# Query halves of half batches 4 to 7: transposed by DMA from SBUF to SBUF in place of TensorE and an eviction

### What does this kernel compute?

```python
Q = split_heads(layernorm(x)) * 32 ** -0.5           # queries from x
K, V = split_heads(ctx[..., :256]), split_heads(ctx[..., 256:])
logits = Q @ K.T + b + -1e30 * (1.0 - mask)
x = x + tanh(g_xattn) * merge_heads(softmax(logits) @ V)
n = layernorm(x)
h = silu(n @ w_gate.T / 127) * (n @ w_up.T / 127)
x = x + tanh(g_ffn) * (h @ w_down.T / 127)
```

### What was edited?

For half batches 4 to 7 the `q_stack` steps are taken out of the list. In their place a `q_turn` step stands right behind the `dup` step: SyncE waits for the doubling copy and issues two transposing DMAs, one for each 128 queries, from `q_parts` straight into `q_stacks` (128 x 1024 f16 each). The row maxima of these half batches wait for both. Half batches 0 to 3 are left as they were.

```diff
+Q_BY_DMA = 4
...
-    queries = lambda h: [("q_stack", h // 2, 2 * (h % 2) + i) for i in range(2)]
+    queries = lambda h: [("q_stack", h // 2, 2 * (h % 2) + i) if h < Q_BY_DMA else None for i in range(2)]
...
         put(("dup", r + 2), when=queued)
+        put(("q_turn", r + 2), when=queued and r + 2 >= Q_BY_DMA)
...
-        put(q[0], when=queued)
+        put(q[0], when=queued and r + 2 < Q_BY_DMA)
...
-        put(q[1], when=queued)
+        put(q[1], when=queued and r + 2 < Q_BY_DMA)
...
+        q_turned = {r: sem(f"q_turned{r}") for r in range(Q_BY_DMA, R)}
...
+                    if kind == "q_turn":
+
+                        r = step[1]
+                        sp.wait_ge(q_doubled, r + 1)
+                        for t in range(2):
+                            qt = 2 * (r % 2) + t
+                            sp.dma_start_transpose(
+                                q_stacks[:, r // 2, :, qt * P:(qt + 1) * P],
+                                q_parts[:, r % NLB, t * NH:(t + 1) * NH, :, :, :].rearrange("p h a l d -> p (h a l d)")
+                            ).then_inc(q_turned[r], 16)
...
-                            pe.wait_ge(*plan.emptied(("q_stack", b, qt)))
+                            if 2 * b + qt // 2 < Q_BY_DMA:
+                                pe.wait_ge(*plan.emptied(("q_stack", b, qt)))
+                            else:
+                                pe.wait_ge(q_turned[2 * b + qt // 2], 32)
```

More of the change, by code:

```diff
@@ L560, in run @@
                     kind = step[0].removeprefix(WIDE)
-                    if kind == "load":
+                    if kind == "q_turn":
[7 more added lines that the diff above has]
+                            ).then_inc(q_turned[r], 16)
+                    elif kind == "load":
                         b = step[1]
```

### Where does the old version spend its time?

The page is one execution under the profiler, slowest core; times in us unless marked ns, Lnnn a source line. Parts: engine busy times, 40 slices in busy tenths (PEclk is TensorE's granted clock), DMA queues, the critical chain, the costliest instruction groups (busy, mean ns, idle before and its releaser), DMA issues.

```text
span 161.3 us, 4203 instructions
## 1 busy us (share of the span) xinstructions
PE 139.9 (87%) x1459; PEld 106.6 (66%) x1459; DVE 122.9 (76%) x348; ACT 102.8 (64%) x215; POOL 91.1 (56%) x139
## 2 busy tenths in 40 slices
PE   0768689958796999999999999999999998899970
PEld 0245557735476787968796879687877857676850
DVE  4887899999997878997899689557944856775731
ACT  4327689967556786767675777666767645466530
POOL 6343360542854694689465946644675578784530
PEclk9999999999999999999999999999999999999998
DMA  4699900000000000010002000100020010010022
GB/s 111 195 358 380 326 4 0 6 0 0 0 4 0 6 0 0 6 65 0 4 0 69 2 0 4 65 6 0 0 69 0 0 65 6 0 65 4 0 71 73
DMA packets 7257, 7.92 MB, mean 49 GB/s; under 512 B 816, under 2 KB 6464, under 8 KB 7232
## 3 DMA queue, kind: packets, MB, share of 16 engines
q1 hardware_dynamic: 7056, 7.34, 13.7%
q10 hardware_dynamic: 176, 0.27, 0.6%
HBM read 5.51 MB, written 2.10 MB: 47 GB/s over the span
## 4 chain that ended last, share of the span: by engine, by line
PE 65%; DVE 21%; issue 6%; POOL 2%; DMA 2%; ACT 2%; POOLq 0%; DVEq 0%; ACTq 0%
PE ps L1305 21%; PE ps L1327 10%; PE ps L1123 4%; PE ps L1237 4%; DVE neg_max L991 4%; PE ps L1243 4%; PE ps L1214 3%; PE ps L1216 3%; PE ps L1184 3%; PE ps L1187 3%; PE ps L1257 3%; PE ps L1277 2%; DVE stats L883 2%; DVE gated L1040 2%; DMA x_sb<-in_x_dram 2%
## 5 line engine op out<-in xcount | busy, mean ns | idle before, releaser
L1305 PE MATMUL ps<-n_t,w_gu_t 128*128 128x256 f16 x384 | 49.9, 273 | 1.1 <-DVE h L1051 0.9
L1305 PEld LDWEIGHTS ps<-n_t,w_gu_t 128*128 128x128 f16 x384 | 36.2, 98 | 10.7 <-ACT n_t L786 2.5
L667 POOL TENSOR_TENSOR h<-h 128x256 f16<-128x256 f32 x48 | 32.2, 672 | 16.8 <-ACT h L804 16.2
L795 ACT ACTIVATE tanh_h<-ps 128x256 f32<-128x256 f32 x48 | 18.4, 384 | 17.4 <-PE ps L1305 17.3
L1327 PE MATMUL ps<-w_d_t,h 128*128 128x256 f16 x192 | 28.3, 272 | 0.8 <-DVE x_sb L862 0.4
L991 DVE TENSOR_REDUCE neg_max<-ps 128x4 f32<-128x512 f32 x32 | 21.5, 686 | 8.3 <-PE ps L1187 7.9
L1040 DVE SCALAR_TENSOR_TENSOR gated<-tanh_h,ps 128x256 f32<-128x256 f32 x48 | 19.8, 412 | 6.7 <-ACT tanh_h L795 6.7
L621 POOL TENSOR_TENSOR rstd<-var_eps,neg_half 128x2 f32<-128x2 f32 x16 | 11.1, 697 | 21.8 <-DVE var_eps L890 21.7
L804 ACT ACTIVATE h<-h 128x256 f16<-128x256 f32 x48 | 20.0, 417 | 5.2 <-DVE h L1051 5.1
L748 ACT ACTIVATE probs<-ps,key_bias 128x512 f32<-128x512 f32 x32 | 22.0, 686 | 0.4 <-PE ps L1216 0.4
L1051 DVE SCALAR_TENSOR_TENSOR h<-ps,gated 128x256 f32<-128x256 f32 x48 | 20.4, 424 | 1.7
(11 more groups left out here) (97 smaller groups left out, 221.9 us busy)
## 6 DMA issues: line engine op xcount, KB each, us to landing
x_sb<-in_x_dram SPq DMA_DIRECT2D x8, 256.0 KB, 8.6
out_dram<-x_sb SPq DMA_DIRECT2D x8, 256.0 KB, 2.1
kv<-in_ctx_dram SPq DMA_DIRECT2D x3, 256.0 KB, 8.3
w_raw<-in_L_ffn_w_gate_dram SPq DMA_DIRECT2D x1, 768.0 KB, 6.8
w_raw<-in_L_ffn_w_up_dram SPq DMA_DIRECT2D x1, 768.0 KB, 8.5
w_raw<-in_L_ffn_w_down_dram SPq DMA_DIRECT2D x1, 768.0 KB, 8.4
kv<-in_ctx_dram ACTq DMA_DIRECT2D x1, 256.0 KB, 3.9
mask_raw<-in_mask_BxS_ik_dram ACTq DMA_DIRECT2D x1, 8.0 KB, 2.3
```

Source lines behind the costliest of these rows:

```text
L667: pool.tensor_tensor(h16[:, r % 2, m, 1, :], h32[:, n % NHB, :], h16[:, r % 2, m, 0, :], ALU.subtract).then_inc(h_low, 1)
L1305: ins = pe.matmul(dst, lhs, rhs, start=(w == 0 and (k, l) == terms[0]), stop=(k, l) == terms[-1], skip_group_check=True)
```

### How fast was the old version?

| | |
|---|---|
| median of 3 runs | 163.39 us (163.21 to 163.62) |
| the profiled execution | 163.07 us, span 161.3 us |
| TensorE busy | 139.9 us (87%) |
| VectorE busy | 122.9 us (76%) |
| ScalarE busy | 102.8 us (64%) |
| GpSimd busy | 91.1 us (56%) |
| share of TensorE in the chain that ended last | 65% |
| query transposes by TensorE (L1123) | 128 in 16 groups of 8 |
| their evictions by ScalarE (L710) | 15, 15.4 us, 1027 ns each |
| granted TensorE clock, mean | 0.996 |

### What was predicted before the run?

TensorE was taken to bound the kernel from 52 to about 116 us; removing eight transpose groups saves 3.8 us on the chain, 3.2 us surviving, with no wait for the DMAs, giving 160.2 us, range 159.0 to 168.0 us.

### Did it help?

Run time went down by 1.1%.

| | before | changed |
|---|---|---|
| median | 163.31 us (163.21 to 163.62, 4 runs) | 161.62 us (160.66 to 162.10, 4 runs) |
| ratio | | 0.9886, 95% interval 0.9837 to 0.9935 |
| the profiled execution, its span | 163.07, 161.3 us | 160.66, 158.9 us |

A forecast was written before the change was run, and what follows sets the result against it.

The forecast's parts named there:

- TensorE bounds the kernel from 52 us on, and what is taken from it shortens the time: From 52 to about 116 us TensorE is busy in all of each 16 us stretch; VectorE has 13.71, ScalarE 11.66 us.
- 3.8 us on the chain, of which 3.2 us survive: Eight removed groups of query transposes on the last-ending chain: 0.62 + 7 x 0.45 = 3.8 us, 3.2 us expected to survive.
- The discount for VectorE, 0.6 us: Part of the 3.8 us lost because VectorE is nearly full and its row maxima sometimes arrive later than TensorE wants.
- The two transposes take 4.2 us, TensorE has 5.0 us, it never waits: After the doubling copy, two DMAs run like successive 2.1 us stores, 4.2 us; about 5.0 us are left before the reading matmul.
- The rival named ahead: Transposes take 8 us; TensorE stands about 3 us before four half batches' row maxima, near 171 us; slower by over 0.3%: 0.38.

The follow-up runs named there:

- the later ten: The changed kernel run again with no edit, beside the experiments on the same chip: 162.13 us (161.22 to 163.66, 10 runs), ratio 0.9955 to the kernel before.
- the three faster kernels beside it: Changed kernel without transposing DMAs, 158.96 us; with them issued but old transposed queries read, 159.67 us; with one semaphore per transpose, 158.45 us.

### Why was the prediction right in direction and only half came?

The measured time, 161.62 us, lies in the range, and the change is faster. The expected saving was 3.2 us and 1.7 us was measured. The main cause of the missing part is one wait: TensorE stands for the second transposing DMA of half batch 5, and that costs 2.0 us of the stretch between the first row maxima of half batches 4 and 5 (16.95 us, against 14.96 us when the transposes are left out or when nobody reads them). A second profile of the same kernel shows 2.15 us. With the one wait for both transposes split in two, one for each, all transposes still in place, the kernel took 158.45 us, as fast as the 158.96 us with no transposes at all. Two errors of the forecast partly cancel, which is luck: TensorE's relief was worth 4.0 us and not 3.2, and the wait that was put at nothing took 2.0 to 2.15 us of it.

- **"TensorE bounds the kernel from 52 us on, and what is taken from it shortens the time": right.** With the transposes left out and nothing in their place the kernel took 158.96 us against 163.17 us before.
- **"3.8 us on the chain, of which 3.2 us survive": too low.** From the copy of half batch 4 to the end the kernel without transposes takes 110.63 us against 114.60 us, so 4.0 us. Half batch 4 gives 1.76 us and not 0.62 + 0.45 = 1.07 us, because a wait goes too: TensorE waited 0.7 us for VectorE to empty a bank (L958, the key stacks) before it could transpose. The waits of TensorE in the kernel before, 45 to 110 us:

```profile
PE ps L1123 <- DVE k_stacks L958: 0.7, 1, 0.7
```

- **The discount for VectorE, 0.6 us: the right engine and nearly the size, but other work.** Half batches 5 and 7 give 0.85 and 0.87 us, but half batch 6 gives 0.35 us instead of 0.90: there the chain crosses to VectorE, and TensorE waits 0.37 us for VectorE's copy of the key stacks (L971) before its first row maximum, not for row maxima that arrive late.
- **"The two transposes take 4.2 us, TensorE has 5.0 us, it never waits": the step that failed.** Undisturbed the pair takes 4.5 us: SyncE needs 1.23 us for the first issue, and the second lands 3.2 us after its own issue begins. That this is near 4.2 us is luck, as the sum is made otherwise: the two don't run one behind the other, and each takes half as long again as the store of 2.1 us. TensorE starts another 0.24 us after the landing. The 5.0 us were read at half batch 7 and came true there (5.05 us in the changed kernel), but at half batch 5 only 4.65 us are left (copy done at 62.15 us, row maxima at 66.80 us when nothing waits). By these numbers even an undisturbed pair, 4.5 + 0.24 us, would be late there by about 0.1 us, an estimate. Disturbed, as at half batch 5 in every profile in which it was transposed by DMA and no instruction was added, the second takes 5.1 to 5.3 us and the pair 6.4 to 6.6 us. The forecast had no margin for a transfer that lands late.
- **The rival named ahead (8 us for the pair, standing before each of four half batches, 171 us) had the right mechanism** with too high a price and in too many places: in the changed kernel's profile 6.4 us at half batch 5, 5.7 us at half batch 6, where TensorE had to wait that long for VectorE anyway, and 4.5 us at the other two. With half batch 5 alone given back to TensorE, the stretch from the first row maximum of half batch 4 to that of 5 fell from 16.95 to 15.86 us, while 4, 6 and 7 kept their savings. For half batch 5 the DMA is a loss of 1.1 us against TensorE, for the other three a gain.

What made the second transpose late: there are 23 pairs of transposes in six profiles. In seven a 16 KB instruction fetch of queue 8 ran while the pair's packets moved. In four of these, all at half batch 5, an 8 KB fetch of queue 14 ran too, and the slower transpose took 5.1 to 5.3 us; in the other three, all at half batch 6, queue 8 fetched alone, and it took 4.1 to 4.7 us. In one pair only queue 14 fetched, and it took 3.9 us. In the 15 others no fetch ran, and the slower took 3.2 to 3.3 us. With 115 small matmuls added to TensorE's first 9 us, queue 8 no longer fetched at half batch 5 but at 6, and the longer standing moved there: 0.21 us at 5, 0.84 us at 6. That is one trial in which a fetch was moved; the rest is that the two come together. The changed kernel, 46 to 51 us, with no fetch:

```profile
q1 hardware_dynamic: 2112, 0.52, 55.0%
...
q_stacks<-q_parts SPq DMA_TRANSPOSE x2, 3.2
```

and from 63 to 69 us, with two (the speed in 40 slices of 0.15 us first):

```profile
GB/s 0 0 39 210 225 218 213 207 200 195 174 87 241 218 212 162 72 19 9 7 215 292 394 45 0 0 0 7 266 336 333 328 328 82 20 27 20 7 0 0
...
q1 hardware_dynamic: 2384, 0.79, 68.9%
q8 instruction: 1, 0.02, 1.1%
q14 instruction: 1, 0.01, 0.3%
...
out_dram<-x_sb SPq DMA_DIRECT2D x1, 256.0 KB, 2.8
q_stacks<-q_parts SPq DMA_TRANSPOSE x2, 4.5
```

The fetch of queue 14 begins at 64.87 us and the one of queue 8 at 66.45 us. Between them, from 65.4 to 66.0 us, hardly anything moves (7 to 72 GB/s), so that queue 8 isn't the whole cause here: the same lull follows queue 14's fetch in the run where it fetched alone.

1.1% of 16 engines over 6 us is one engine held for 1.06 us. That a transpose spread over all 16 engines waits for the one that is held is an inference from this, and so is the share of the store, whose packets follow on the same queue: at half batch 5 it was issued at 66.29 us, before the transpose had landed, and wasn't varied by itself. Without a fetch such a store did no harm: at half batch 6 of the kernel with the split wait it was issued at 81.19 us, about 0.4 us before the second transpose landed, and that one took 3.2 to 3.3 us. The Trainium skill, "Runtime: NRT & Kernel Launch", section "Instruction fetch mechanics", says that each sequencer refills its instructions in 16 KiB blocks through a DMA queue of its own; the packets of queue 8 agree (0.21 MB in 13 packets on the page before), while those of queue 14 are of 8 KB. By its "DMA: Bandwidth & Descriptors", section "Queues, rings and completion order", an engine switches between queues at packet boundaries only, so that a packet of this size is not interrupted; the rows fit this and can't show it.

Two things stay open. Between the changed kernel's two medians (161.62 and 162.13 us) and the kernel with the split wait (158.45 us) there are 3.2 and 3.7 us, while the profiles account for 2.3 to 2.4 us of it after the copy of half batch 4. In the same way the medians give the change 1.7 us in the first comparison and 1.0 us in the second, the profiles 1.7 to 1.8 us after that copy. The changed kernel's mean granted clock was 0.984 to 0.992 in its first four runs and 0.961 to 0.993 in the later ten, that of the three faster kernels beside it 0.996 to 1.000. The kernel before had 0.969 to 0.982 in 11 of its 26 runs beside the experiments, so the change isn't needed for it. The changed kernel's first profile has a stretch at the lower level (1.2 GHz) from 36.0 to 39.4 us, before the first transposing DMA, and it cost nothing there: the copy of half batch 4 began at 45.59 us, against 45.55 us in the kernel without transposes, which had no such stretch. Whether the change makes it more frequent wasn't tried.

### What carries over to other kernels?

Work taken off the bounding engine is worth its time on the chain plus the waits it brought with it, but what replaces it must fit in the time between its input and its reader with room for its slowest case, not for the median: here 4.5 us fitted in the 5.05 us at half batch 7, and 6.4 us did not fit in the 4.65 us at half batch 5. Read that time at every place where the change acts, not at one. Before sending a transfer, ask which part of it the first reader needs, and give each part its own semaphore; that alone turned a gain of 1.0 us into one of 4.7 us, both against the same runs of the kernel before. Where a wait sits at the same place in profile after profile, look at everything on the DMA engines in that window, the instruction fetches too, before calling it chance.

### What did the runs show of the hardware?

- A transposing DMA of 128 x 1024 f16 from SBUF to SBUF (1,056 packets, nearly all of 256 bytes) holds SyncE for 1.23 to 1.34 us and lands 3.1 to 3.3 us after its issue begins when no instruction fetch runs beside it; beside one an issue took up to 2.13 us and a landing up to 5.3 us. A plain 256 KB store holds SyncE for 0.37 to 0.40 us and lands in 2.1 to 2.2 us by the median of each kernel.
- In the 0.125 us slices of the changed kernel's trace from 46 to 51 us a pair of transposes moves mostly 190 to 220 GB/s (238 at its highest). Stores reach 316 to 358 GB/s in the slices that they fill. The Trainium skill, "Advanced Engine Details and Errata", section "X-Bar Transpose (TRN2)", expects 350 to 400 GB/s and transposes as fast as regular DMAs; this case measured little more than half of that speed, and the measurement decides.

The speed of the pair in the trace, 46 to 51 us, in 40 slices:

```profile
GB/s 0 0 0 0 0 0 0 0 0 0 78 217 221 213 213 221 215 199 186 174 136 92 207 238 217 193 209 219 213 199 205 115 17 0 0 0 0 0 0 0
```

- Adding 115 matmuls to TensorE's idle start moved the fetches of queue 8 against the rest of the program: the first one behind the doubling copy of half batch 5 came 4.3 us after it in the changed kernel, and 7.3 us after it with the matmuls added. With that, which transfer landed latest changed, 60 us further on.
